# The last group of attention heads, in two parts by queries

## The chip, the cores and the metric

The kernel runs on all 8 cores of one Trainium2 chip (trn2). Each core computes a quarter of the queries of one of the two sequences and exchanges nothing with the others. The metric is the device time of the slowest core in microseconds; before, it was 299.9 us (median of three runs, 299.06 to 303.35).

## The reference

```python
x = L0_attn_x                                    # (2, 2048, 256)
x = x + 0.5 * ffn(layernorm(x))                  # 8 experts, 256 x 256 each
x = x + attention(layernorm(x))                  # 16 heads of 16
x = x + 0.5 * ffn(layernorm(x))

# ffn: gates = softmax(x Wr + br); out = sum over e of (gates_e > 0.5) * (x We_e + be_e)
# attention, after the projections of q, k and v:
scores = einsum('bhqd,bhkd->bhqk', q, k) * scale
scores = where(causal, -inf, scores)
out = einsum('bhqk,bhkd->bhqd', softmax(scores), v)
return out @ wo + bo
```

## The kernel before, in words

A core owns Q = 512 of the 2048 queries, 32 of every 128, so that causal masking costs every core the same. Its queries are 4 query tiles of 128 (`QT`), the keys 16 key tiles of 128 (`NT`). The 16 heads are 4 groups of 4 (`G`, `HG`), a group is two pairs of heads (`PAIRS`), and the steps of a group are these:

- **Maxima** ("max"). For each head, query tile a and key block c of 512 keys (c up to a): a product on PE into a bank of PSUM (L1086), which DVE reads to a maximum per query (L1481, or L1484 with the mask on the diagonal block). A group has 4 + 8 + 12 + 16 = 40 of these, of which the 16 of query tile 3 come last. The banks are a ring of three (`SHARED`, 4, 5 and 7), so PE waits when DVE is three behind. In groups 2 and 3 two heads sit in the two halves of the array's rows, and two maxima that stand side by side run at once.
- **Fold, turn, store.** "m_fold": DVE folds the maxima of a group and splits them in a high and a low part (L1538, L1541, POOL L787). "m_turn": PE turns them (L1207), DVE copies them to `mrow` (L1547), and the SP queue stores `mrow` in two rows of the queries (L614, semaphore `c_mst`), so that the scores come out with the maximum already taken off.
- **Scores and exponentials.** A unit is a set of key tiles whose columns fill a bank; for each unit and pair of heads, p: products for the two heads (L1221), the mask added by one more product each (L1225), and one exponential over both heads on ACT (L903). The two heads of a pair have banks 2p and 2p + 1, so the next scores of the same p wait for this exponential. Key tile j is seen only by queries from 32 j on (`OWN * j`). Groups 0 to 2 have 9 units: (0), (j, 16 - j) for j = 1 to 7, (8). The last group has 16 units, one for each key tile, 512 - 32 j columns wide.
- **Values** ("pv"): the four heads' products of the exponentials with v (L1238), added up in bank 6, two units behind the scores (`LAG`). After a group, ACT copies bank 6 (L924), PE turns it (L1247, "o_turn"), DVE divides by the sums.

In the last group this end is taken by query tiles: when key tiles up to 4 a + 3 are done, tile a is complete, and its own chain starts: "t_out" (ACT copy, L929), "t_turn" (L1254), "t_heads" (L1260), "t_proj" (L1269), the norm, "t_rows" (L1276), the router ("t_logits" L1283, "t_back" L1290, "t_gate", "t_mask" L1296), each with a turn on PE and a reader on ACT or DVE between; they use banks 4, 5 and 7 (`TILE_BANKS`), a bank being written again only once its last reader is done. t_turn waits for all maxima of the program to be read. Behind it stand the second ffn's products ("chunk", 6 products each, L1306, four banks in a ring) and DVE's weighted sums ("combine", L1371).

What sets the order is `attention_steps`: it lays all steps in one list, and each engine runs its own share of that list strictly in this order. A small planner keeps a clock per engine, charges costs written as constants (0.56 us of DVE per maximum) and puts maxima of later groups between scores and values (`fill`, `take`) as long as DVE's clock is less than 0.8 us ahead. All maxima of a group must stand before its first score. The steps of the last tiles (`stage`) are put in once no maxima are left.

Of the kernel before, what the change touches and what calls it, by code (L numbers as in the profile page):

```python
# [23 lines left out]
P = 128  # L24
# [59 lines left out]
Unit = namedtuple("Unit", "tiles width")  # L84


def key_units(g):

    pairs = [(0,)] + [(j, NT - j) for j in range(1, NT // 2)] + [(NT // 2,)]
    units = []
    for tiles in [(j,) for j in range(NT)] if g == G - 1 else pairs:
        placed, width = [], 0
        for j in tiles:
            placed.append((j, width))
            width += Q - OWN * j
        units.append(Unit(tuple(placed), width))  # L100
    return units


def attention_steps():
# [21 lines left out]
    for g in range(1, G):  # L126
        later += max_steps(g, range(QT)) + [("m_fold", g)]
# [29 lines left out]
    def fill(cost):  # L157
# [5 lines left out]
        if not later:  # L163
            stage()

    def values(g, i, unit):
# [4 lines left out]
        j = unit.tiles[0][0]  # L171
        if g == G - 1 and j % TPB == TPB - 1:
            order.append(("t_out", j // TPB))
            tiles.append((clock["pe"] + TILE_STAGES[0][1], 0, j // TPB))
# [95 lines left out]
def build_program(nc, shapes):  # L270
# [9 lines left out]
    with ExitStack() as ctx:  # L280
# [171 lines left out]
        fs = semaphores("fs", EXPERTS)  # L452
# [28 lines left out]
        c_mst = [sem(f"c_mst{g}") for g in range(G)]  # L481
# [31 lines left out]
        def first_columns(bank, unit):  # L513
# [4 lines left out]
            second = unit.tiles[1][1]  # L518
            return bank.rearrange("p (s c) -> p s c", c=OWN)[:, 0:second // OWN + 1:second // OWN, :]

        def nmax_view(g):
            return nmax[:, g % 2, :, :].rearrange("p (a e) t -> p a e t", e=2)

        def split_view(g, r):
            return mhl[:, g % 2, :, r, :, :].rearrange("p e a t -> p a e t")
# [28 lines left out]
        def _(sp):  # L554
# [42 lines left out]
            with sp.If(more_than_fast(sp)):  # L597
                sp.wait_ge(fs["scattered"], 16 * len(MORE_UNITS))
# [11 lines left out]
            def store_maxima(g, slot):  # L610
                sp.wait_ge(c_read, slot.n + 1)
                for y in range(2):
                    p0, m0 = HALF * y + ROWS, 2 * PAIRS * y
                    sp.dma_start(qs[g // 2][p0:p0 + 2, g % 2 * PAIRS:(g % 2 + 1) * PAIRS, y, :].bitcast(F32),  # L614
                                 mrow[m0:m0 + 2 * PAIRS, :].bitcast(F32)).then_inc(c_mst[g], 16)
# [11 lines left out]
            with sp.If(more_than_fast(sp)):  # L627
                sp.wait_ge(fs["moved"], 16 * len(MORE_UNITS))
# [16 lines left out]
        def _(pool):  # L645
# [57 lines left out]
            def moves(f, units):  # L703
                def gather(u, dst, table, name):
                    src, at = rows(table, units[u])
# [3 lines left out]
                for u in range(2):  # L709
                    gather(u, gxn, xn_d, "gathered")  # L710
                for u in range(2):
                    gather(u, gx, given["x"], "fetched")
                for u in range(len(units)):
                    inverse_root(f, u_mean_var[:, u % 2, 1:2], u_rstd[:, u % 2:u % 2 + 1], u, u + 1)
                    pool.wait_ge(f["xn2"], u + 1)
                    for src, table, done in ((xn2, xn_d, "scattered"), (gx, x1_d, "moved")):
                        dst, at = rows(table, units[u])
                        pool.indirect_dma_start(out=dst, out_offset=at, in_=src[:, u % 2, :], in_offset=None,
                                                bounds_check=S - 1, oob_is_err=False).then_inc(f[done], 16)
                    if u + 2 < len(units):  # L720
# [6 lines left out]
            with pool.If(more_than_fast(pool)):  # L727
                pool.wait_ge(ff["scattered"], 16 * len(FAST_UNITS))
                pool.wait_ge(ff["moved"], 16 * len(FAST_UNITS))
                moves(fs, MORE_UNITS)  # L730
                pool.wait_ge(fs["scattered"], 16 * len(MORE_UNITS))
                pool.wait_ge(fs["moved"], 16 * len(MORE_UNITS))
# [65 lines left out]
        def _(act):  # L798
# [23 lines left out]
            def experts_scalar(f, units):  # L822
                for u in range(units):
# [4 lines left out]
                    if u:  # L828
                        masks_scalar(f, u - 1)
                masks_scalar(f, units - 1)  # L830
# [11 lines left out]
            experts_scalar(ff, len(FAST_UNITS))  # L842
            with act.If(more_than_fast(act)):
                experts_scalar(fs, len(MORE_UNITS))
# [4 lines left out]
            with act.If(more_than_fast(act)):  # L849
                act.wait_ge(fs["moved"], 16 * len(MORE_UNITS))  # L850
# [47 lines left out]
            for e in STEPS:  # L898
# [26 lines left out]
                elif e[0] == "t_out":  # L925
                    a = e[1]
                    act.wait_ge(c_pv, count_pv(G - 1, TPB * a + TPB - 1))
# [28 lines left out]
        def _(pe):  # L956
# [38 lines left out]
            def experts_tensor(f, units, turn, x_of, ready):  # L995
# [11 lines left out]
                turn(0)  # L1007
# [683 lines left out]
```

## Time and profile before

| | |
|---|---|
| time, median of 3 runs | 299.9 us (299.06 to 303.35) |
| the profiled execution | 300.5 us, of which 299.0 us span |
| cores | spans 296.0 to 299.0 us, granted clock 0.953 to 0.963 |
| PE, DVE, ACT, POOL busy | 86%, 64%, 48%, 22% of the span |
| attention with its values, first to last value product | 152.2 to 261.2 us |
| second ffn, first product to end | 261.2 to 299.0 us |

The busy shares are means over stages. In the last third of the span DVE is busy in nine tenths of a slice up to some 226 us, and hardly until 261 us; PE shows nine tenths all the way, but its matmuls are pipelined and drawn longer than the array works on them. So the intervals between the starts of one kind of instruction say more here than busy time does.

### The profile page before, as it was taken

Reading aid. Unit: us, or ns where it says so; the run is one execution under the profiler, and the core shown is the slowest. Engines: PE = TensorE matmul, PEld = TensorE weight load, DVE = VectorE, ACT = ScalarE, POOL = GpSimd, SP = SyncE. Lnnn points to the kernel's source line nnn. Section 1 sums busy time; section 2 is a strip of 40 time slices with the busy share of each in tenths; the row PEclk is TensorE's granted clock in tenths of the full one; section 3 lists DMA queues with packets and bytes.
Section 4 is the critical chain, followed back from the end, with each engine's and each line's share of the span. In section 5 each row is a group of like instructions: output and inputs, shape, how many; then the busy total and the mean of one; then the engine's idle time right before and its main releaser. Section 6 shows DMA issues by size and latency. Waiting matters only on the chain.

```text
span 299.0 us, 4795 instructions; the slowest of 8 cores (296.0 to 299.0 us)
## 1 busy us (share of the span) xinstructions
PE 258.6 (86%) x1721; PEld 156.0 (52%) x1721; DVE 190.5 (64%) x498; ACT 144.2 (48%) x213; POOL 64.4 (22%) x96
## 2 busy tenths in 40 slices
PE   3779266929899998898999999999999999989995
PEld 1324124713566765476567655554455445666673
DVE  2580595640157779889888899998994012346874
ACT  0045600000768684687665545655558887522100
POOL 9830032140137564670000210000000001001000
PEclk9959969975999999999799999999999999999999
DMA  5999843016302200000410000000000000000000
GB/s 149 196 336 206 193 153 91 0 42 171 112 2 70 71 0 0 2 0 0 98 30 2 1 2 2 0 3 4 0 2 4 0 2 1 2 0 3 18 35 18
DMA packets 13211, 15.14 MB, mean 51 GB/s; under 512 B 1926, under 2 KB 10638, under 8 KB 13168
## 3 DMA queue, kind: packets, MB, share of 16 engines
q1 hardware_dynamic: 12800, 14.00, 18.2%
q0 software_dynamic: 384, 0.80, 0.9%
q8 instruction: 15, 0.25, 0.4%
q14 instruction: 12, 0.10, 0.1%
HBM read 11.70 MB, written 3.80 MB: 52 GB/s over the span
## 4 chain that ended last, share of the span: by engine, by line
PE 71%; DVE 13%; issue 5%; POOL 4%; ACT 3%; DMA 2%; POOLq 0%; DVEq 0%; ACTq 0%
PE psum L1086 12%; PE psum L1238 10%; PE psum L1221 8%; PE psum L1306 7%; PE psum L1003 4%; PE psum L988 3%; DVE pmax L1481 3%; PE psum L1142 2%; PE psum L1128 2%; PE psum L1162 2%; PE psum L1096 2%; PE psum L1097 2%; PE psum L960 2%; DVE unread_max L1484 2%; DMA gxn<-xn_d,idx 2%
## 5 line engine op out<-in xcount | busy, mean ns | idle before, releaser
L903 ACT ACTIVATE prob<-psum 128x1024 f32<-128x1024 f32 (+15 forms) x86 | 70.5, 846 | 41.3 <-PE psum L1225 40.3
L1086 PE MATMUL psum<-ks,qs 128*128 128x512 f32 (+1 forms) x160 | 61.5, 469 | 5.0 <-DVE pmax L1481 2.1
L1481 DVE TENSOR_REDUCE pmax<-psum 128x1 f32<-128x512 f32 x96 | 61.1, 684 | 6.3 <-PE psum L1086 5.9
L1221 PE MATMUL psum<-qs,ks 64*128 64x32 f32 (+24 forms) x256 | 43.4, 331 | 0.9 <-ACT prob L903 0.8
L1484 DVE CUSTOM_DVE_ANT_0 unread_max<-psum,mask_q 128x512 f32<-128x512 f32 x64 | 41.9, 685 | 3.3 <-PE psum L1086 2.8
L1086 PEld LDWEIGHTS psum<-ks,qs 128*128 128x128 f32 (+1 forms) x160 | 26.6, 189 | 21.0 <-issue 8.9
L1238 PE MATMUL psum<-prob,vg 128*17 128x512 f32 (+15 forms) x512 | 37.5, 396 | 0.0
L1221 PEld LDWEIGHTS psum<-qs,ks 64*128 64x128 f32 (+1 forms) x256 | 30.6, 188 | 13.0 <-ACT prob L903 6.6
L960 PE MATMUL psum<-before,ones_b 128*128 128x512 bf16 x50 | 17.3, 522 | 11.0 <-DMA xn_d<-xn,idx 6.4
L1306 PE MATMUL psum<-wet_r,ks 128*128 128x512 f32 x96 | 25.2, 407 | 0.0
L1225 PE MATMUL psum<-mask_right,mask_left 64*128 64x32 bf16 (+3 forms) x172 | 20.6, 194 | 0.0
L787 POOL TENSOR_TENSOR mhl<-nmax,mhl 128x16 f32<-128x16 f32 x4 | 0.9, 223 | 90.6 <-DVE mhl L1541 90.6
L1306 PEld LDWEIGHTS psum<-wet_r,ks 128*128 128x128 f32 x96 | 17.3, 189 | 4.5 <-issue 0.9
L1238 PEld LDWEIGHTS psum<-prob,vg 128*17 128x17 f32 x512 | 10.6, 96 | 14.7 <-issue 12.7
L960 PEld LDWEIGHTS psum<-before,ones_b 128*128 128x128 bf16 x50 | 6.1, 127 | 20.9 <-issue 14.4
L1508 DVE TENSOR_TENSOR vg<-psum,bv_s 128x256 f32<-128x256 f32 x16 | 6.0, 419 | 15.8 <-PE psum L1142 15.8
L1225 PEld LDWEIGHTS psum<-mask_right,mask_left 64*128 64x128 bf16 (+1 forms) x172 | 10.2, 95 | 5.4 <-issue 2.1
L684 POOL TENSOR_TENSOR rstd<-mean_var,eps_s 128x4 f32<-128x4 f32 (+1 forms) x8 | 1.8, 227 | 45.1 <-DVE mean_var L1577 42.0
L756 POOL TENSOR_TENSOR qs<-gel_q,qs 16x512 fp32r<-16x512 f32 x8 | 10.2, 1280 | 5.8 <-ACT qs L892 5.2
L1003 PE MATMUL psum<-wet_r,xh_a 128*128 128x512 f32 x32 | 10.5, 408 | 0.4 <-DVE xl_a L1390 0.4
L1331 DVE BATCH_NORM_STATS2 stats<-xs 128x6 f32<-128x256 f32 x16 | 5.6, 413 | 7.2 <-POOL sel L663 4.6
L1371 DVE SCALAR_TENSOR_TENSOR x_own<-psum,half_mask,x_own 128x256 f32<-128x256 f32 x16 | 7.7, 482 | 3.2 <-PE psum L1306 3.2
(200 smaller groups left out, 393.4 us busy)
## 6 DMA issues: line engine op xcount, KB each, us to landing
xs<-x_dram SPq DMA_DIRECT2D x4, 512.0 KB, 7.9
wet_s<-wet_dram SPq DMA_DIRECT2D x4, 512.0 KB, 14.5
xn_d<-xs SPq DMA_DIRECT2D x4, 512.0 KB, 10.1
xs<-xn_d SPq DMA_DIRECT2D x4, 512.0 KB, 7.1
cos_s<-cos_t_dram SPq DMA_DIRECT2D x4, 256.0 KB, 3.2
sin_s<-sin_t_dram SPq DMA_DIRECT2D x4, 256.0 KB, 3.9
x_d<-x_dram SPq DMA_DIRECT2D x1, 512.0 KB, 12.4
x_own<-x_d SPq DMA_DIRECT2D x4, 128.0 KB, 4.6
```

The lines of the kernel that those rows point to most:

```text
L756: pool.tensor_tensor(query, gel_q[rows, :, :], query.bitcast(F32), ALU.subtract).then_inc(bs["query"], 1)
L903: act.activation(prob[:, prob_slot(g, i), 2 * p:2 * p + 2, 0:unit.width], psum[:, 2 * p:2 * p + 2, 0:unit.width], ACT.Exp, scale=SCALE).th ...
L960: pe.matmul(psum[:, 7, :], ones_b[:, :], before[:, :].unsqueeze(1).to_broadcast([P, TPB, P]), start=True, stop=True)
L988: last = pe.matmul(psum[0:NE, 4 + n % 2, :], wrt_s[:, k, :], xnT_of(n)[:, k, :], start=(k == 0), stop=(k == KT - 1))
L1003: last = pe.matmul(psum[:, q % RING, :], x_of(u, x, k), wet_r[:, w, k, c * BLK:(c + 1) * BLK], start=(n == 0), stop=(n == 3 * KT - 1))
L1086: pe.matmul(psum[:, slot.bank, :], qpair(g, h // 2)[rows, h % 2, a * P:(a + 1) * P], kpair(g, h // 2)[rows, c * BLK:(c + 1) * BLK], start= ...
L1221: pe.matmul(psum[:, 2 * p + x, at:at + Q - OWN * j], kpair(g, p)[rows, j * P:(j + 1) * P], qpair(g, p)[rows, x, OWN * j:Q], start=(at == 0 ...
L1225: last = pe.matmul(first_columns(psum[:, 2 * p + x, :], unit), mask_left[rows, :], mask_right[rows, :].unsqueeze(1).to_broadcast([rows.sto ...
L1238: last = pe.matmul(psum[h * VW:h * VW + VC, 6, OWN * j:Q], vg[:, j, g * HG + h, :], prob[:, prob_slot(g, i), h, at:at + Q - OWN * j], star ...
L1306: last = pe.matmul(psum[:, q % RING_OWN, :], (xh_e, xl_e)[x][:, k, a * P:(a + 1) * P], wet_r[:, w, k, c * BLK:(c + 1) * BLK], start=(n == ...
L1481: dve.reduce_max(best, psum[:, slot.bank, :], AX_X).then_inc(c_read, 1)
L1484: dve.tensor_tensor_reduce(out=unread_max[:, slot.n % 2, :], in0=psum[:, slot.bank, :], in1=mask_q[:, :], scale=1.0, scalar=LOWEST, op0=AL ...
```

## The change

Three things, all in the last group (g = 3), and two of the planner's constants.

1. Its queries are split. The units of part one serve queries 0 to 383 (query tiles 0 to 2) with key tiles 0 to 11: (0), (1, 8), (2, 6), (3, 5), (4, 7, 10), (9, 11). Part two serves queries 384 to 511 (tile 3) with all 16 key tiles, four to a unit. There are 10 units in place of 16, and the same 4352 columns per head. The mask of the last group becomes one product for each head and key tile, as before.
2. Its maxima are folded, turned and stored in two steps (`FOLDS`): those of query tiles 0 to 2 before part one, those of tile 3 before part two. So 16 maxima of the group may stand beside part one. Fold, turn and store are there five times, not four.
3. Tiles 0, 1 and 2 are complete after units 3, 4 and 5, tile 3 after unit 9 (`TILE_DONE`).

The planner charges 0.60 us of DVE per maximum of groups 1 and 2 and 0.78 for group 3, not 0.56, and lets the steps of the last tiles in only when no turn is outstanding. The rest of the diff gives two sets of semaphores one name (the second set served a branch for more chosen rows that does not run with these inputs), and is cut below.

```diff
+Tile = namedtuple("Tile", "j at first end")
+FOLDS = tuple((g, range(QT)) for g in range(G - 1)) + ((G - 1, range(QT - 1)), (G - 1, range(QT - 1, QT)))
+LAST_TILES = ((0,), (1, 8), (2, 6), (3, 5), (4, 7, 10), (9, 11))
+TILE_DONE = {3: 0, 4: 1, 5: 2, 9: 3}
...
-    pairs = [(0,)] + [(j, NT - j) for j in range(1, NT // 2)] + [(NT // 2,)]
-    units = []
-    for tiles in [(j,) for j in range(NT)] if g == G - 1 else pairs:
+    def unit(tiles, first, end):
         placed, width = [], 0
         for j in tiles:
-            placed.append((j, width))
-            width += Q - OWN * j
-        units.append(Unit(tuple(placed), width))
-    return units
+            start = max(first, OWN * j)
+            placed.append(Tile(j, width, start, end))
+            width += end - start
+        return Unit(tuple(placed), width)
+
+    if g < G - 1:
+        return [unit(tiles, 0, Q) for tiles in [(0,)] + [(j, NT - j) for j in range(1, NT // 2)] + [(NT // 2,)]]
+    return ([unit(tiles, 0, Q - P) for tiles in LAST_TILES] +
+            [unit(range(j, j + TPB), Q - P, Q) for j in range(0, NT, TPB)])
...
-    for g in range(1, G):
-        later += max_steps(g, range(QT)) + [("m_fold", g)]
+    for f, (g, query_tiles) in list(enumerate(FOLDS))[1:]:
+        later += max_steps(g, query_tiles) + [("m_fold", f)]
...
-            clock["dve"] = max(clock["dve"], clock["pe"]) + 0.56
+            clock["dve"] = max(clock["dve"], clock["pe"]) + (0.60 if step[1] < G - 1 else 0.78)
...
-        if not later:
+        if not later and not turns and not outputs:
             stage()
...
-        if g == G - 1 and j % TPB == TPB - 1:
-            order.append(("t_out", j // TPB))
+        if g == G - 1 and i in TILE_DONE:
+            order.append(("t_out", TILE_DONE[i]))
...
+    def maxima_of(f):
+        while ("m_fold", f) in later:
+            take()
+        while turns and turns[0][1][1] <= f:
+            order.append(turns.pop(0)[1])
+
     for g in range(G):
-        while any(step[1] == g for step in later):
-            take()
-        while turns and turns[0][1][1] == g:
-            order.append(turns.pop(0)[1])
+        maxima_of(g)
         for i, unit in enumerate(key_units(g)):
+            if g == G - 1 and i == len(LAST_TILES):
+                maxima_of(G)
...
+                    if g == G - 1 and i == len(LAST_TILES) and p == 0:
+                        pe.wait_ge(c_mst[G], 16 * MSTORES)
...
-                        after(pe, c_osb, G - 1 + unit.tiles[0][0] // TPB)
+                        after(pe, c_osb, G - 1 + sum(done < i for done in TILE_DONE))
...
-                    for a in range(QT):
-                        dve.tensor_reduce(nmax[:, g % 2, :, a], pmax[:, g % 2, :, a, 0:a + 1], AX_X,
+                    for a in query_tiles:
+                        dve.tensor_reduce(nmax[:, f % 2, :, a], pmax[:, g % 2, :, a, 0:a + 1], AX_X,
```

Three places show what this makes of PE's order; in each the rows of before stand first. In the rows `ks,qs` are the operands of a maximum, `qs,ks` those of scores, `prob,vg` of values, and `osb`, `att`, `xn_e` those of the tile steps.

The first is PE in group 2, from the values of one unit to those of the next.

```order
L1238 MATMUL psum<-prob,vg 17x480 x4
L1238 MATMUL psum<-prob,vg 17x32 x4
L1086 MATMUL psum<-ks,qs 128x512 x2
L1221 MATMUL psum<-qs,ks 128x416 x2
L1221 MATMUL psum<-qs,ks 128x96 x2
L1225 MATMUL psum<-mask_right,mask_left 128x2x32 x2
L1086 MATMUL psum<-ks,qs 128x512 x2
L1221 MATMUL psum<-qs,ks 128x384 x2
L1221 MATMUL psum<-qs,ks 128x128 x2
L1225 MATMUL psum<-mask_right,mask_left 128x2x32 x2
L1086 MATMUL psum<-ks,qs 128x512
L1238 MATMUL psum<-prob,vg 17x448 x4
```

```order
L1265 MATMUL psum<-prob,vg 17x480 x4
L1265 MATMUL psum<-prob,vg 17x32 x4
L1099 MATMUL psum<-ks,qs 128x512 x2
L1238 MATMUL psum<-qs,ks 128x416 x2
L1238 MATMUL psum<-qs,ks 128x96 x2
L1245 MATMUL psum<-mask_right,mask_left 128x2x32 x2
L1238 MATMUL psum<-qs,ks 128x384 x2
L1238 MATMUL psum<-qs,ks 128x128 x2
L1245 MATMUL psum<-mask_right,mask_left 128x2x32 x2
L1099 MATMUL psum<-ks,qs 128x512
L1265 MATMUL psum<-prob,vg 17x448 x4
```

Two of the five maxima between the values have left; they stand later.

The second is PE in the last group, from one values step to the next but one: key tiles 6 and 7 before, the first units of part two after.

```order
L1238 MATMUL psum<-prob,vg 17x352 x4
L1221 MATMUL psum<-qs,ks 128x288 x2
L1225 MATMUL psum<-mask_right,mask_left 128x32 x2
L1269 MATMUL psum<-wo_s,attT 128x256 x2
L1221 MATMUL psum<-qs,ks 128x256 x2
L1225 MATMUL psum<-mask_right,mask_left 128x32 x2
L1238 MATMUL psum<-prob,vg 17x320 x4
L1221 MATMUL psum<-qs,ks 128x256 x2
```

```order
L1238 MATMUL psum<-qs,ks 128x128 x16
L1287 MATMUL psum<-ident,att 128x128 x2
L1265 MATMUL psum<-prob,vg 17x96 x4
L1265 MATMUL psum<-prob,vg 17x32 x4
L1281 MATMUL psum<-ident,osb 128x128
L1238 MATMUL psum<-qs,ks 128x128 x8
L1296 MATMUL psum<-wo_s,attT 128x256 x2
L1238 MATMUL psum<-qs,ks 128x128 x8
L1287 MATMUL psum<-ident,att 128x128 x2
L1265 MATMUL psum<-prob,vg 17x128 x16
```

The scores of part two are eight short products in a row for each unit and pair, without a mask except in the last unit.

The third is PE from the last values to the second chunk of the second ffn.

```order
L1238 MATMUL psum<-prob,vg 17x32 x4
L1306 MATMUL psum<-wet_r,ks 128x512 x6
L1260 MATMUL psum<-ident,att 128x128 x2
L1276 MATMUL psum<-ident,xn_e 128x128 x2
L1254 MATMUL psum<-ident,osb 128x128
L1306 MATMUL psum<-wet_r,ks 128x512 x6
```

```order
L1265 MATMUL psum<-prob,vg 17x32 x4
L1296 MATMUL psum<-wo_s,attT 128x256 x2
L1310 MATMUL psum<-unread_max,wrt_s 8x128 x2
L1303 MATMUL psum<-ident,xn_e 128x128 x2
L1333 MATMUL psum<-wet_r,ks 128x512 x6
L1281 MATMUL psum<-ident,osb 128x128
L1317 MATMUL psum<-ident,xnT_other 128x8
L1310 MATMUL psum<-unread_max,wrt_s 8x128 x2
L1333 MATMUL psum<-wet_r,ks 128x512 x6
```

Tile 2's projection, tile 0's logits and tile 1's rows now stand ahead of the first chunk; tile 0's turn back of the logits (L1317, `xnT_other`) and its mask have moved behind it.

## Rows read from the trace of the kernel before

**Rows 1.** Busy time by stretch: us from:to, length, then PE, PEld, DVE, ACT, POOL (instructions), clock.

```profile
188.60:237.40 48.80, 46.26 (x495) 24.92 (x494) 36.51 (x89) 31.84 (x36) 0.45 (x2) 1.00 0.01 2
237.40:261.20 23.80, 23.27 (x266) 12.31 (x263) 5.91 (x23) 17.65 (x39) 1.50 (x4) 1.00 0.01 2
261.20:295.20 34.00, 32.47 (x153) 22.42 (x141) 22.15 (x69) 5.29 (x19) 1.56 (x4) 1.00 0.04 12
```

**Rows 2.** Timeline of PE, values in group 1: start us, length us, engine, line, shape, count.

```profile
188.60 1.06 PE L1238 MATMUL psum<-prob,vg 128*17 128x480 f32 x16
...
195.31 1.06 PE L1238 MATMUL psum<-prob,vg 128*17 128x416 f32 x16
...
198.01 1.06 PE L1238 MATMUL psum<-prob,vg 128*17 128x384 f32 x16
```

**Rows 3.** Timeline of PE, values and the maxima's turn in group 2.

```profile
223.01 1.06 PE L1238 MATMUL psum<-prob,vg 128*17 128x448 f32 x16
...
225.29 1.06 PE L1238 MATMUL psum<-prob,vg 128*17 128x416 f32 x16
...
227.28 1.06 PE L1238 MATMUL psum<-prob,vg 128*17 128x384 f32 x16
...
228.27 0.60 PE L1207 MATMUL psum<-ident,mhl 128*8 128x128 f32 x4
```

**Rows 4.** Timeline, DVE reading maxima and PE waiting for it (in brackets: idle, releaser).

```profile
190.96 0.46 PE L1086 MATMUL psum<-ks,qs 64*128 64x512 f32 x1 [0.29 <-DVE pmax L1481]
...
207.53 2.48 DVE L1481 TENSOR_REDUCE pmax<-psum 128x1 f32<-128x512 f32 x4 [0.19 <-PE psum L1086]
```

**Rows 5.** Timeline, weight loads of scores, mask and the values behind them.

```profile
229.16 0.31 PEld L1221 LDWEIGHTS psum<-qs,ks 64*128 64x128 f32 x4
...
229.51 0.10 PEld L1225 LDWEIGHTS psum<-mask_right,mask_left 64*128 64x128 bf16 x2
...
229.65 0.13 PEld L1238 LDWEIGHTS psum<-prob,vg 128*17 128x17 f32 x8
...
259.21 0.21 PEld L1221 LDWEIGHTS psum<-qs,ks 64*128 64x128 f32 x2
...
259.49 0.13 PEld L1238 LDWEIGHTS psum<-prob,vg 128*17 128x17 f32 x8
```

**Rows 6.** Groups by line and shape: weight loads of the scores, busy us, mean ns.

```profile
L1221 PEld LDWEIGHTS psum<-qs,ks 64*128 64x128 f32 x192 | 19.0, 186 | 10.8 <-ACT prob L903 6.6 <-issue 3.1
```

**Rows 7.** Timeline, weight loads of values of 512, 96, and 64 + 32 columns, and what follows.

```profile
237.41 0.13 PEld L1238 LDWEIGHTS psum<-prob,vg 128*17 128x17 f32 x8
...
238.39 0.42 PEld L1247 LDWEIGHTS psum<-ident,osb 128*128 128x128 f32 x4 [0.85 <-issue]
...
259.77 0.14 PEld L1254 LDWEIGHTS psum<-ident,osb 128*128 128x128 f32 x1 [0.16 <-issue]
...
260.93 0.24 PEld L1238 LDWEIGHTS psum<-prob,vg 128*17 128x17 f32 x16
...
261.23 1.23 PEld L1306 LDWEIGHTS psum<-wet_r,ks 128*128 128x128 f32 x6
```

**Rows 8.** Timeline, steps of the last tiles and what they wait for.

```profile
247.57 0.38 ACT L934 COPY attT<-psum 128x256 f32<-128x256 f32 x1
...
248.03 0.73 PEld L1269 LDWEIGHTS psum<-wo_s,attT 128*128 128x128 f32 x4
...
263.67 0.41 PE L1276 MATMUL psum<-ident,xn_e 128*128 128x128 f32 x2 [0.55 <-ACT attT L934]
...
267.05 0.60 PE L1283 MATMUL psum<-unread_max,wrt_s 128*8 128x128 f32 x4 [0.61 <-DVE x_own L1573]
...
272.83 0.27 PE L1296 MATMUL psum<-ident,half_mask 128*8 128x128 f32 x1 [0.26 <-DVE half_mask L1595]
```

**Rows 9.** Timeline, the last store of maxima and the scores behind it.

```profile
229.62 1.25 SPq L614 DMA_DIRECT2D qs<-mrow  x2
...
232.99 0.47 PE L1221 MATMUL psum<-qs,ks 64*128 64x512 f32 x2
```

More of the change, by code:

```diff
@@ L517, in first_columns, with nmax_view, split_view @@
                 return bank[:, 0:OWN].unsqueeze(1)
[L518 removed]
+            second = unit.tiles[1].at
             return bank.rearrange("p (s c) -> p s c", c=OWN)[:, 0:second // OWN + 1:second // OWN, :]
[L521 to L525, printed above, removed]
+        def nmax_view(f):
+            return nmax[:, f % 2, :, :].rearrange("p (a e) t -> p a e t", e=2)
+        def split_view(f, r):
+            return mhl[:, f % 2, :, r, :, :].rearrange("p e a t -> p a e t")
         def kpair(g, p):
@@ L822, in experts_scalar @@
             def experts_scalar(f, units):
-                for u in range(units):
+                for u in units:
                     act.wait_ge(f["turned"], u + 1)
@@ L1005, in products @@
                     last.then_inc(f["chunk"], 1)
-                turn(0)
-                for u in range(units):
-                    if u + 1 < units:
+                turn(units[0])
+                for u in units:
+                    if u < units[-1]:
                         turn(u + 1)
@@ L1217, in _ @@
                     after(pe, c_exp, count_scores(g, i, p) - 2)
-                    for j, at in unit.tiles:
+                    masked = [tile.at for tile in unit.tiles if tile.first == OWN * tile.j]
+                    for tile in unit.tiles:
                         for x in range(2):
                             rows = slice(HALF * x, HALF * (x + 1)) if g in ROW_GROUPS else slice(0, P)
-                            pe.matmul(psum[:, 2 * p + x, at:at + Q - OWN * j], kpair(g, p)[rows, j * P:(j + 1) * P],
-                                      qpair(g, p)[rows, x, OWN * j:Q], start=(at == 0), stop=False, skip_group_check=True)
@@ L1223, in _ @@
-                    for x in range(2):
-                        rows = slice(HALF * x, HALF * (x + 1)) if g in ROW_GROUPS else slice(0, P)
-                        last = pe.matmul(first_columns(psum[:, 2 * p + x, :], unit), mask_left[rows, :],
-                                         mask_right[rows, :].unsqueeze(1).to_broadcast([rows.stop - rows.start, len(unit.tiles), OWN]),
-                                         start=False, stop=True, skip_group_check=True)
+                            last = pe.matmul(psum[:, 2 * p + x, tile.at:tile.at + tile.end - tile.first],
+                                             kpair(g, p)[rows, tile.j * P:(tile.j + 1) * P], qpair(g, p)[rows, x, tile.first:tile.end],
+                                             start=(tile.at == 0), stop=(not masked and tile is unit.tiles[-1]),
+                                             skip_group_check=True)
@@ L1391, in low @@
                                       xh_a[:, u % 2, :, :].bitcast(F32), ALU.subtract).then_inc(f["low"], 1)
-                masks(0)
-                low(0)
-                for u in range(len(units)):
-                    if u + 1 < len(units):
+                masks(units[0])
+                low(units[0])
+                for u in units:
+                    if u < units[-1]:
                         masks(u + 1)
```

97 lines of the change are left out of this document (56 added, 41 removed).

## The prediction, made before the changed kernel had run

> **What bounds it now.** I read the busy time by stretch first, then the timeline of PE by the starts of the value products, since one values step stands in every unit, then what ended each wait. From 188.6 us to the first values of the last group at 237.4 us [rows 1], the units are not alike. In group 1, with five maxima between one values step and the next, two intervals take 6.71 us, 3.35 each; with four, 2.70 [rows 2]. In group 2 the last interval with three takes 2.28, and with none 1.99 [rows 3]. So readings cost 0.65 each at the top and about 0.1 at the bottom: at five, DVE sets the pace (five readings of 0.62 are 3.1 us [rows 4], and PE stands before a maximum until DVE has read a bank [rows 4]); at three or fewer, PE's own work does. After the last maximum DVE does little: 5.91 us in the 23.8 of the last group [rows 1]. DVE is thus a bound for about two groups and idle in the third. Behind 261.2 us PE is the bound again, with DVE at 22 of 34 us [rows 1].
>
> **The change, part by part.** The sums are made against the profiled execution, 300.5 us, which stands 0.6 above the median of 299.9.
>
> *Maxima spread over more units.* The order holds 56 readings in the 17 intervals from group 1's second values to the last group's first, where before there were 52, because four have left the intervals ahead. Before, nine of the 17 hold five, one four, one three and six none; now three hold five and fourteen hold three (one of them two). Three at 3.35 are 10.1. For an interval of three the row says 2.28, and 2.70 for four is the upper bound; I take 2.4, near the first, since the only difference is that the third reading now stands alone in front of the values, not between scores. Fourteen are 33.6. To these come two turns of maxima at 0.6 [rows 3] and the turn of group 1's output, the same four turns, at 0.6: 1.8; and three joined units whose masks are apart, 0.14 each [rows 5], 0.4. Sum 45.9 against 48.8: **2.9 us less**. The four readings that left the intervals ahead are worth between 0.1 and 0.65 each; in group 0, where heads use all rows of the array, PE weighs more, so I take the middle, 0.33: **1.3 less**. All 160 readings are done by the last group's first values, so nothing of them is left behind.
>
> *Scores of the last group.* One tile of 32 columns takes 0.28 from its first load to the values' load, mask included, and a unit of 512 columns in two tiles 0.49 [rows 5]: 0.44 ns a column, 0.27 for a unit, 0.14 of it the mask. Per pair of heads before: 16 x 0.27 + 4352 x 0.44 ns = 6.2. After: ten first loads at 0.13, 16 masks at 0.14, the same columns, and 18 further tiles. One pair of loads takes 0.21 and two pairs 0.31 [rows 5], so a further tile costs up to 0.10 where its columns don't hide it; I take 0.06, as long tiles hide it. That is 1.3 + 2.2 + 1.9 + 1.1 = 6.5; for both pairs **0.6 more**. A unit of four tiles of 128 comes to 0.56 without mask.
>
> *Values.* 512 columns take 0.98, 96 take 0.28: 0.12 and 1.68 ns a column; 64 and 32 together take 0.30, so a further tile costs 0.02 [rows 7]. Before 16 x 0.12, after 10 x 0.12 and 18 x 0.02: **0.35 less**.
>
> *A fifth fold, turn and store.* The turn is 0.6 on PE: **0.6 more**. The fold lies on DVE, which is then idle; POOL has nothing else. On SP's queue two stores are added, behind the earlier ones and ahead of the outputs, which come with the second ffn's end. What can be late is the first score of part two, which now waits for the store. Before, 4.7 us lay between the last turn's start (228.27) and the scores that need its store (232.99) [rows 3, 9], and the store was not what they waited for. Now the turn, two values steps and four scores lie between, 0.6 + 2.0 + 1.8 = 4.4 us. At most 0.3 is exposed; I take none. If it is, all of PE's queue stands behind it.
>
> *Tiles 0 to 2 complete within three units.* Their steps move; each costs PE what it did, so what is ahead of the first chunk (tile 2's projection, tile 1's rows) is saved behind it, and tile 0's mask the other way round. What is new are waits. ACT has 17.65 us of work in 23.8 [rows 1], and its exponentials are now long: tile 0's copy between heads and projection stands behind two of them, 0.9 each by the mean (31.84 us over 36 instructions [rows 1]); before, behind a shorter one, it came at 247.57 and the projection's loads at 248.03 [rows 8]. And tile 0's logits stand right behind tile 2's projection, in the same bank, as they did for tile 1 at 0.61 [rows 8]. Two waits of 0.6: **1.2 more**. Behind the first chunk four waits stood before, the first 0.55 and the last 0.26 [rows 8]; the new order has four of the kind too (the turn back of tile 0's logits behind tile 3's turn, tile 2's rows behind tile 3's heads, its logits behind tile 3's projection, tile 1's mask behind DVE): **no change**. Tile 0's mask comes later, but the sums that need it may wait until four banks are full, past the fourth chunk.
>
> Sum: -2.9 - 1.3 + 0.6 - 0.35 + 0.6 + 1.2 = -2.15, so 298.3 us for an execution like the profiled one and **297.8 us** as a median.
>
> **The rivals.**
>
> *A, slower: weight loads pace the short tiles.* A load of 128 columns takes 186 ns [rows 6], a product of 128 columns streams in 56. If the eight loads of a four-tile score ran in turn it would take 1.5 us, not 0.56: eight times 0.93 is 7.4, **305.2 us**. It decides from 0.82 us a score on: there the gain is gone. Against it: four loads ended within 0.31 [rows 5], 78 ns each. But no row has more than four in a line.
> The Trainium skill ("TensorE: Matmul & The Clock Gate", section "LDWEIGHTS (loading the stationary operand)") says that a load's time goes with its columns, 128 / 1.2 = 107 ns, whatever the rows it fills. Eight in turn would be 0.86 us by that, and the time about 300.2: no gain. The rows 5 show less than that, as loads for the two halves of the rows run side by side.
>
> *B, faster: nothing waits.* The intervals of three cost 2.28 as in the row (-1.7), the two waits ahead of the chunks don't come (-1.2), and those behind them, some 2 us before, go too, because rows and projections of all tiles are further along: 297.8 - 4.9 = **292.9 us**. For it: DVE will be free when each step asks. Against: three of the four pairs of steps share a bank by the order itself.
>
> *C, no gain: the tile steps bunch.* Three tiles run through the same three banks and the same ACT within 10 us, behind full exponentials. Were each of their six copies on ACT to hold PE up by 0.6, not two of them, 2.4 are added: **300.2 us**, no change. For it: two exponentials of 0.9 a unit fill most of PE's 1.99 in an interval without maxima [rows 1, 3], so ACT has little slack. Against: in the units where they fall PE has two four-tile scores and four-tile values more to do, 1.1 and 1.0 us by the prices above, beside the steps.
>
> **How the numbers follow.** Forecast 0.53, A 0.09, B 0.22, C 0.16. Range: the low end takes B whole, 292.9; the high end takes the interval of three at 2.70 (14 x 0.3 = 4.2), which also covers C: 302.0. A's full price is left out, with the edge of B. About 2% is what a measurement of this kernel can tell from no change: 293.9 and 305.9. Faster by more: most of B, 0.18. Slower by more: only A with a late store on top, 0.04. The rest 0.78.
>
> **What would show it.** In the changed trace: values steps of group 2 at 2.3 to 2.5 us apart; the last group's first values near 233 us, not 237.4; four-tile scores at 0.5 to 0.65 from load to next load; the first chunk within a microsecond of 261 us; the stretch from there to the last value of DVE shorter by the 1.4 us of steps done ahead. A is right if loads of part two stand end to end at 0.19; C if PE's waits for ACT copies come to over 3 us; B if the last chunk starts before 286 us. The prediction is wrong at its root if group 2's intervals stay above 2.7, as then DVE or ACT, not PE, paces three readings.

## The result, and the profile after

The changed kernel took **298.7 us** (median of 20 executions, 296.28 to 302.81) beside 300.86 us for the kernel before (20 executions): a ratio of 0.9921, 95% interval 0.9892 to 0.995, some 2.4 us less. This ratio and those below take only fast executions, as in some executions of any kernel here a lower granted clock makes the time longer. The forecast was 297.8 us, 2.15 below the kernel before. The size came out; three of the terms that it was added up from did not: the spread of the maxima, the scores and the tail.

The profiled execution of after is one of 297.55 us; core 6 is the slowest, 295.4 us. A core enters the attention anywhere from 147 to 156 us after its first instruction, so stretches are compared within a core, from the first values step of group 0 on. First the busy time of core 6 by stretch: from, to, length, then PE, weight loads, DVE, ACT, POOL (instructions), granted clock as a share of 2.4 GHz, DMA.

```profile
185.85:201.35 15.50, 15.05 (x164) 8.52 (x163) 14.39 (x39) 9.54 (x11) 0.22 (x1) 1.00 0.01 2
201.35:205.20 3.85, 2.52 (x28) 1.28 (x28) 2.37 (x5) 1.20 (x3) 0.00 (x0) 1.00 0.03 9
205.20:209.15 3.95, 3.95 (x31) 1.90 (x30) 1.99 (x4) 1.79 (x3) 0.00 (x0) 0.57 0.00 0
209.15:211.09 1.94, 1.94 (x24) 1.19 (x23) 1.55 (x5) 1.94 (x4) 0.00 (x0) 1.00 0.00 0
211.09:232.89 21.80, 21.80 (x269) 12.36 (x268) 18.21 (x40) 16.51 (x20) 0.22 (x1) 1.00 0.01 2
232.89:257.80 24.91, 23.79 (x406) 16.74 (x406) 8.12 (x27) 16.51 (x27) 1.88 (x6) 1.00 0.01 2
257.80:295.40 37.60, 31.32 (x137) 21.63 (x136) 23.30 (x74) 5.10 (x19) 1.39 (x4) 0.98 0.04 15
```

The first five lines answer to the first line of [rows 1], the sixth to its second: group 1's second values to the last group's first took 48.80 us and now take 47.04, and the last group 24.91 for 23.80. The third line is the surprise: in 3.95 us the granted clock is 0.57, that is the lower of its two levels most of the time, where the stretch before had 1.00 throughout. The line above it says what came first: 3.85 us with PE busy for 2.52.

For the eight cores of this profile and of the one before I took the starts of the values steps, of the first chunk, and the end; the differences, median over cores, in us; (g, i) stands for the values of group g's unit i, both counted from 0:

```
                         (0,0) to (1,1)  to (3,0)  to first chunk  to the end    sum
before                        36.37        48.79        23.82         37.79    146.8
after                         34.96        47.03        24.92         37.66    144.6
after, forecast of terms      35.1         45.9         27.3          36.4     144.6
```

(The forecast's terms: -1.3; -2.9; 0.6 - 0.35 + 0.6 + 1.2 for the last group, with 1.4 of steps moved into it; -1.4 for the tail.) The sums agree, the parts don't: the spread gained less by 1.1, the last group lost less by 2.3, the tail gained less by 1.3.

What answers to [rows 2, 3]: the timeline of PE, values steps (start us, length us), where all intervals hold three or two readings.

```profile
214.24 1.06 PE L1265 MATMUL psum<-prob,vg 128*17 128x480 f32 x16
216.59 1.06 PE L1265 MATMUL psum<-prob,vg 128*17 128x448 f32 x16
218.95 1.06 PE L1265 MATMUL psum<-prob,vg 128*17 128x416 f32 x16
221.18 1.06 PE L1265 MATMUL psum<-prob,vg 128*17 128x384 f32 x16
...
232.89 0.84 PE L1265 MATMUL psum<-prob,vg 128*17 128x384 f32 x8
```

Three readings take 2.35 and 2.36 us, two 2.23, where five took 3.35: the order's spread works as forecast. The loss lies ahead of it. The groups of the page, with the idle time ahead of them and its main releaser:

```profile
L1238 PE MATMUL psum<-qs,ks 64*128 64x128 f32 (+24 forms) x304 | 40.9, 308 | 1.6 <-DMA qs<-mrow 1.3
L1099 PE MATMUL psum<-ks,qs 128*128 128x512 f32 (+1 forms) x160 | 61.6, 471 | 3.5 <-DVE pmax L1508 1.1
```

1.3 of the scores' 1.6 us of idle time are a wait for a DMA, the store of maxima; [rows 9] had a store that nothing waited for. The timeline of all engines shows which one (in brackets idle time and releaser):

```profile
200.16 0.60 PE L1220 MATMUL psum<-ident,mhl 128*8 128x128 f32 x4
201.15 0.67 DVE L1575 CAST mrow<-psum 8x512 fp32r<-8x512 f32 x1
201.85 1.25 SPq L627 DMA_DIRECT2D qs<-mrow  x2
204.41 0.50 PE L1238 MATMUL psum<-qs,ks 64*128 64x512 f32 x2 [1.32 <-DMA qs<-mrow]
```

It is not the new, fifth store but that of **group 2**, in the middle of group 1: the turn of its maxima, DVE's copy, the store, and the first scores of group 2, 4.25 us from first to last, with too little between. Before, 6.1 us lay there (core 6):

```profile
200.48 0.60 PE L1207 MATMUL psum<-ident,mhl 128*8 128x128 f32 x4 [0.20 <-DVE pmax L1484]
206.59 0.70 PE L1221 MATMUL psum<-qs,ks 64*128 64x512 f32 x2
```

The planner's higher price for a reading (0.60 for 0.56) moved group 2's fold and turn one unit back; its first scores stand where they stood.

### The profile page after: what moved, and what is told of

Same layout as the page of the kernel before. It is cut to its first block, busy times and chain, and to the rows that moved or that the text cites. A ratio compares the mean times of both kernels' runs of the same rounds, so it can differ in the third digit from the quotient of the medians.

```text
span 294.9 us, 5069 instructions; the slowest of 8 cores (291.5 to 295.4 us)
## 1 busy us (share of the span) xinstructions
PE 256.8 (87%) x1869; PEld 158.9 (54%) x1869; DVE 192.6 (65%) x500; ACT 141.5 (48%) x201; POOL 64.6 (22%) x97
## 4 chain that ended last, share of the span: by engine, by line
PE 73%; DVE 12%; issue 5%; POOL 4%; DMA 3%; ACT 3%; POOLq 0%; DVEq 0%; ACTq 0%; SPq 0%
PE psum L1099 13%; PE psum L1265 11%; PE psum L1238 8%; PE psum L1333 7%; PE psum L1016 4%; PE psum L1001 3%; PE psum L1155 2%; PE psum L1141 2%; PE psum L1175 2%; PE psum L1109 2%; PE psum L1110 2%; PE psum L973 2%; PE psum L1296 1%; PE psum L982 1%; DMA gxn<-xn_d,idx 1%
## 5 line engine op out<-in xcount | busy, mean ns | idle before, releaser
L916 ACT ACTIVATE prob<-psum 128x1024 f32<-128x1024 f32 (+5 forms) x74 | 67.7, 956 | 39.3 <-PE psum L1245 33.0
L1238 PE MATMUL psum<-qs,ks 64*128 64x128 f32 (+24 forms) x304 | 41.0, 308 | 1.5 <-DMA qs<-mrow 1.3
L1265 PE MATMUL psum<-prob,vg 128*17 128x128 f32 (+15 forms) x608 | 37.2, 366 | 0.0
L1238 PEld LDWEIGHTS psum<-qs,ks 64*128 64x128 f32 (+1 forms) x304 | 32.9, 192 | 7.7 <-issue 2.2
L973 PE MATMUL psum<-before,ones_b 128*128 128x512 bf16 x50 | 19.1, 565 | 11.0 <-DMA xn_d<-xn,idx 6.4
L1265 PEld LDWEIGHTS psum<-prob,vg 128*17 128x17 f32 x608 | 13.9, 97 | 18.3 <-issue 14.7
L1245 PE MATMUL psum<-mask_right,mask_left 64*128 64x64 bf16 (+3 forms) x108 | 13.8, 199 | 0.0
L924 ACT ACTIVATE ks<-psum,cols_s 128x1024 fp32r<-128x1024 f32 x8 | 8.8, 1114 | 1.7 <-PE psum L1110 1.7
L867 ACT COPY xnT<-psum 128x1024 f32<-128x1024 f32 x2 | 2.0, 1014 | 15.6 <-PE psum L1086 15.6
L1523 DVE SCALAR_TENSOR_TENSOR by_cos<-psum,br_s,cos_s 128x512 f32<-128x512 f32 (+1 forms) x8 | 4.4, 551 | 7.6 <-PE psum L1125 5.7
```

The costliest lines, as they stand in the source:

```text
L916: act.activation(prob[:, prob_slot(g, i), 2 * p:2 * p + 2, 0:unit.width], psum[:, 2 * p:2 * p + 2, 0:unit.width], ACT.Exp, scale=SCALE).th ...
L973: pe.matmul(psum[:, 7, :], ones_b[:, :], before[:, :].unsqueeze(1).to_broadcast([P, TPB, P]), start=True, stop=True)
L1238: last = pe.matmul(psum[:, 2 * p + x, tile.at:tile.at + tile.end - tile.first], kpair(g, p)[rows, tile.j * P:(tile.j + 1) * P], qpair(g, p ...
L1245: last = pe.matmul(first_columns(psum[:, 2 * p + x, :], unit), mask_left[rows, :], mask_right[rows, :].unsqueeze(1).to_broadcast([rows.sto ...
L1265: last = pe.matmul(psum[h * VW:h * VW + VC, 6, cols], vg[:, tile.j, g * HG + h, :], prob[:, prob_slot(g, i), h, tile.at:tile.at + tile.end ...
```

## The experiments

Every run is set against the kernel before on the same chip, as a ratio with its 95% interval. On these chips the kernel before took 302.1 to 302.4 us.

### The turn somewhat sooner, and a unit sooner

The first edits the planner's pause between fold and turn, the second the price of a reading in groups 1 and 2.

```
-            turns.append((clock["dve"] + 1.5, ("m_turn", step[1])))
+            turns.append((clock["dve"] + 0.9, ("m_turn", step[1])))
```
```
-            ... + (0.60 if step[1] < G - 1 else 0.78)
+            ... + (0.56 if step[1] < G - 1 else 0.78)
```

> One change to the changed kernel: the planner lets a turn of maxima stand 0.9 us behind its fold instead of 1.5, so that group 2's turn comes right behind the values of unit (1, 5), one score and one maximum sooner (some 0.85 us); the number of readings in each interval stays. Theory S (group 2's first scores wait for the store of the maxima, 4.3 us behind the turn's start, and the granted clock halves behind that wait): the wait of 1.3 us shrinks to 0.3 to 0.6, the clock stays at its upper level there, the two intervals in front of the values of (1, 7) and (1, 8) fall from 3.84 and 3.94 to about 2.6 and 2.4 by the core's median, and the time by 0.9 (the wait alone) to 2.4 us (with the clock), to about 296.5 us. Rival D (VectorE paces these intervals; the wait only shows where PE stands): the two intervals stay above 3.3 each, and the time at 298.7.

> One number of the changed kernel: the planner counts a reading of groups 1 and 2 with 0.56 again, one of group 3 with 0.78 as before. Group 2's fold and turn come a whole unit sooner (some 6 us ahead of the scores that need the store); group 0's last intervals hold five readings again instead of four (three more readings from (0, 0) to (1, 1)), and behind them fewer. Theory S: no wait for the store and no fall of the clock, 2.8 us less on most cores; (0, 0) to (1, 1) goes back from 35.0 to 36.4 us, 1.4 more, and the intervals with 5, 3 and 3 readings that become 3, 2 and 1 give 1.2: in sum some 2.5 less, 296.2 us. Rival D: what group 0 takes back is not given again, 299 to 300 us.

The first took 298.23 us, ratio **0.9877** (0.9817 to 0.9938); the second 296.72, **0.9798** (0.975 to 0.9845). The first's timeline on core 0, and its stretch between the values of (1, 7) and (1, 8), which on after's core 6 had 0.57 in the column of the clock:

```profile
202.07 0.60 PE L1220 MATMUL psum<-ident,mhl 128*8 128x128 f32 x4
203.61 1.25 SPq L627 DMA_DIRECT2D qs<-mrow  x2
206.18 0.50 PE L1238 MATMUL psum<-qs,ks 64*128 64x512 f32 x2 [0.82 <-DMA qs<-mrow]
```
```profile
207.00:209.40 2.40, 2.40 (x34) 1.22 (x37) 1.61 (x4) 1.42 (x2) 0.00 (x0) 1.00 0.00 0
```

The wait shrank by 0.5 us, less than I expected (0.3 to 0.6 should have been left, 0.82 was), since the scores come sooner too. The clock stays at its upper level there, on all eight cores. The interval to (1, 7) fell from 3.84 to 3.34, that to (1, 8) from 3.94 to 2.37, by the cores' median: 0.5 by the shorter wait, and **1.57 by the clock behind it**. Some of the 1.57 comes back: on the five cores of after whose clock fell the next interval takes 1.94 to 1.99 us, on the other three 2.19 to 2.21, and from (1, 1) to (3, 0) the five take 47.03 to 47.12, the three 45.71 to 45.74. In the end the clock costs 1.3 us. Rival D, that DVE sets these intervals, had both above 3.3: the first is at 3.34 by the wait that is left, the second refutes it. The time alone does not decide, as this run's interval overlaps that of the changed kernel.

With the turn a whole unit sooner nothing waits. Core 7, the store's issue and the scores that need it, then the stretches from (1, 6) to (1, 7) and on to group 2's first values:

```profile
204.25 1.25 SPq L627 DMA_DIRECT2D qs<-mrow  x2
207.62 0.48 PE L1238 MATMUL psum<-qs,ks 64*128 64x512 f32 x2
```
```profile
206.10:208.40 2.30, 2.30 (x31) 1.10 (x31) 1.94 (x6) 1.68 (x4) 0.00 (x0) 1.00 0.01 4
208.40:213.00 4.60, 4.60 (x57) 2.45 (x60) 4.22 (x9) 3.75 (x6) 0.00 (x0) 1.00 0.00 0
```

(1, 1) to (3, 0) took 42.75 us on the median core, 4.3 less than after and 6.0 less than before; (0, 0) to (1, 1) went back to 36.38, as expected. Of the 4.3 us the stall is 2.6, 1.3 of wait and 1.3 of clock; the other 1.7 goes with the four readings that stand ahead of (1, 1) again, where they cost 1.4. So the 1.4 us that the change saved ahead of (1, 1) came back behind it, and the stall of 1.3 to 2.6 us came on top.

### The two halves of the change alone

Without the spread: the split of the last group, all readings at 0.56. Without the split: the kernel before, with group 3's readings at 0.64.

```
 after:  - (0.60 if step[1] < G - 1 else 0.78)   + 0.56
 before: - 0.56                                  + (0.56 if step[1] < G - 1 else 0.64)
```

> The changed kernel with the planner's old price of 0.56 for all readings: the last group is split, but maxima stand five to a unit again and all end before unit (2, 4). Theory S with the terms as the trace gives them: the way from (0, 0) to the last group's first values is that of the kernel before, 85.2 us, with no wait for a store; the last group's 24.9 us against 23.8 remain, and the tail stays: about 1 us over the kernel before, 301.5 to 302. By the forecast's own terms for the last group (2.05 more) it would be 302.9. Rival E (the split itself gains, by joined tiles): 299.5 or less.

> The kernel before with one number changed: a reading of group 3 counts 0.64 instead of 0.56, so that its maxima stand four to a unit instead of five and end two units later; the last group is not split. One score stands between group 3's turn and its first scores. Theory S: the intervals from (1, 4) on give 4 us less by the prices of five, four and three readings (3.35, 2.70, 2.3), and the wait for the store, 4.3 us from the turn's start less 1.2 of turn and score, takes 3 us and 1.5 more by the clock behind it: 300 to 302 us, no gain, with a DMA wait of about 3 us ahead of the last group's first scores. Rival F (a store is hidden by other work; the split was not needed for the spread): 296 to 297.5 us, the wait under 1 us.

Split alone: 303.85 us, ratio **1.0029** (0.9994 to 1.0064); its stretches are 36.38, 49.39, 24.33 and 37.65, 147.8 in sum, 1.0 over the kernel before, as expected, and rival E falls. The parts are not those expected: the fifth turn lies ahead of (3, 0) here, so that the second stretch has 0.6 more than before and the last group only 0.5. By itself the split gains nothing.

Spread alone: 303.44 us, ratio **1.004** (1.0004 to 1.0077), a little slower. Group 3's store has but one score between turn and need; core 2, timeline and then the stretches from (2, 6) to (2, 7) and on to (2, 8):

```profile
230.71 0.60 PE L1207 MATMUL psum<-ident,mhl 128*8 128x128 f32 x4
232.06 1.25 SPq L614 DMA_DIRECT2D qs<-mrow  x2
234.62 0.55 PE L1221 MATMUL psum<-qs,ks 64*128 64x512 f32 x2 [2.96 <-DMA qs<-mrow]
```
```profile
229.72:235.15 5.43, 2.47 (x33) 1.26 (x29) 0.68 (x1) 1.83 (x3) 0.20 (x1) 0.98 0.01 3
235.15:238.40 3.25, 3.25 (x28) 1.28 (x24) 0.00 (x0) 1.55 (x2) 0.00 (x0) 0.51 0.00 0
```

PE waited 2.94 to 2.96 us and then ran at the lower clock, on all eight cores, as theory S had it; rival F falls. What the spread gains goes into the store. So at these prices each part needs the other: without the split the last group's scores need all of the maxima, and there is no unit left beside which tile 3's could be read. Whether a smaller spread, with more than one score behind the turn, gains without the split was not run.

### The changed kernel again

> The changed kernel itself, beside the others on one chip. Theory S: 2.5 us over the kernel that differs in group 2's price alone, which gave 0.980 of the kernel before, so 0.988 to 0.992 of it; the first scores of group 2 wait 1.2 to 1.4 us for the store on every core, and the granted clock falls to half behind it on most. Rival (the earlier gain of that kernel is chance between chips): a ratio under 0.985.

300.33 us, ratio **0.9945** (0.9908 to 0.9981). The wait was 1.31 to 1.33 us on all eight cores; the granted clock fell behind it on four of them (in the first profile on five), where I had expected most. The ratio lies above the 0.988 to 0.992 that I expected, which its interval still reaches, and its interval is clear of 0.985. The three kernels with the turn a unit sooner that ran on this chip have 0.979 to 0.982 (below), so the gain of that turn is not one of chips.

### The tail: units of two tiles, steps of one bank apart

In the tail PE waits more than before. The timelines of PE behind the last group's first values, all rows with a wait over 0.2 us; in [rows 8] the three last are before's in the tail.

```profile
236.85 0.53 PE L1238 MATMUL psum<-qs,ks 64*128 64x256 f32 x6 [0.23 <-ACT prob L916]
...
245.81 1.13 PE L1296 MATMUL psum<-wo_s,attT 128*128 128x256 f32 x4 [0.29 <-ACT attT L947]
...
257.10 0.60 PE L1310 MATMUL psum<-unread_max,wrt_s 128*8 128x128 f32 x4 [0.61 <-DVE x_own L1601]
...
260.21 0.20 PE L1317 MATMUL psum<-ident,xnT_other 8*128 8x8 f32 x1 [0.63 <-DVE att L1594]
...
263.30 0.41 PE L1303 MATMUL psum<-ident,xn_e 128*128 128x128 f32 x2 [0.40 <-ACT attT L947]
...
266.58 0.60 PE L1310 MATMUL psum<-unread_max,wrt_s 128*8 128x128 f32 x4 [0.61 <-DVE x_own L1601]
...
269.49 0.27 PE L1323 MATMUL psum<-ident,half_mask 128*8 128x128 f32 x1 [0.55 <-DVE gate L1372]
...
278.95 1.64 PE L1333 MATMUL psum<-wet_r,ks 128*128 128x512 f32 x6 [0.66 <-DVE xn_e L1394]
```

Behind the first chunk (257.80) five waits come to 2.85 us; before, three came to 1.42 [rows 8]. Four edits on top of the kernel with the turn a unit sooner test whether these waits hold the tail: part two in eight units of two tiles; a pause of 0.6 or 0.3 us, planned, between the end of a tile step and the next step in the same bank, another step being taken meanwhile; and two tiles with 0.3.

```
-            [unit(range(j, j + TPB), Q - P, Q) for j in range(0, NT, TPB)])
+            [unit(range(j, j + 2), Q - P, Q) for j in range(0, NT, 2)])
```
```
-        tiles.sort()
-        if not tiles or tiles[0][0] > clock["pe"]:
+        ready = [t for t in sorted(tiles) if max(t[0], held.get(TILE_BANKS.get(TILE_STAGES[t[1]][0]), 0.0)) <= clock["pe"]]
+        if not ready:
...
+        if name in TILE_BANKS:
+            held[TILE_BANKS[name]] = clock["pe"] + cost + 0.3
```

> Group 2's turn a unit sooner as in the run before with that change; and part two of the last group in eight units of two key tiles instead of four units of four. By the forecast's prices four more units cost 0.4 us for values and 0.6 for scores, both pairs of heads together, 1.0 in all; their eight more exponentials fall beside PE. The tile steps of tiles 0 to 2 then lie nearly all ahead of the first chunk, between more units. Theory T (the tail keeps its length only because five of its steps stand right behind a step of the same bank or behind VectorE, 2.85 us of waits on PE against 1.42 before; the steps themselves cost what they did): ahead of the last chunks the waits fall under 1.5 us, and from the last group's first values to the end it takes 62.3 + 1.0 - 1.4 or less, some 61.9 us, time 296 to 297. Rival B (the last group is set by its count of units: scores, values and exponentials, no slack between): 63.3 us or more, time 297.5 to 298. Rival A of the forecast (weight loads pace the four-tile scores): the two-tile units take half the time each, no change by them.

> Group 2's turn a unit sooner, and the planner takes a tile step only when 0.6 us have passed since the end of the last step in the same bank, and another step meanwhile: logits of tile 0 then stand behind the first chunk, tile 0's turn back behind the second, tile 0's mask behind the fourth; the units stay. Theory T: three or four of the five waits of 0.4 to 0.66 us in the tail go, from the last group's first values to the end 62.3 - 1.5 = 60.8 us, time 295.2. Rival C (the time of the tail hangs on tile 0's way to the sums: what is put later there comes back as a wait of the fifth chunk for a bank): the wait for the sums grows from 0.66 to 2 us or more and the stretch stays at 62 or above, time 296.5 or more.

> As the run with 0.6 us between two steps of one bank, with 0.3: tile 0's turn back comes behind the second chunk too, but ahead of tile 3's heads, and rows of tile 0 stay where they were. Theory T: 61.0 to 61.4 us from the last group's first values to the end, 295.5. Rival C: 62 or above.

> Group 2's turn a unit sooner, part two in eight units of two key tiles, and 0.3 us between two steps of one bank. Theory T: of the 1.6 us that PE waited in the tail of the run with eight units most goes, and from the last group's first values to the end it takes 59.8 to 60.3 us (60.4 with four units and the same spacing), the time some 295. Rival C: tile 3's turn, now behind the third chunk, comes late for its own chunks, and the last chunks wait 1 us or more for its rows: 61 us or more.

```
on top of the sooner turn   us       ratio    95% interval      (3,0) to first chunk   to the end    both
nothing more                296.72   0.9798   0.975 to 0.9845          24.68              37.66      62.3
two tiles a unit            297.25   0.9819   0.9771 to 0.9867         27.12              34.10      61.2
0.6 us between              296.05   0.9793   0.975 to 0.9837          23.56              38.48      62.0
0.3 us between              295.65   0.9789   0.9741 to 0.9837         23.33              37.04      60.4
two tiles, 0.3 us           293.74   0.9731   0.9679 to 0.9782         27.13              32.46      59.6
```

What PE waited for behind the last group's first values (in total, times, longest), in this order of 0.6 us between steps, of 0.3, and of the last kernel:

```profile
PE psum L1336 <- DVE xn_e L1397: 1.5, 2, 0.8
PE psum L1336 <- DVE xn_e L1401: 0.5, 1, 0.5
PE psum L1345 <- ACT maskT L969: 0.5, 1, 0.5
```
```profile
PE psum L1336 <- DVE xn_e L1397: 0.6, 1, 0.6
PE psum L1336 <- DVE xn_e L1401: 0.6, 1, 0.6
PE psum L1326 <- DVE half_mask L1626: 0.5, 1, 0.5
```
```profile
PE psum L1290 <- ACT attT L950: 0.3, 1, 0.3
```

With 0.6 rival C was right, though by the clock: the waits for a bank go, but tile 0's gate comes late and the chunks' ring (L1336) waits 2.0 us for the sums on the core shown, which kept its clock. On six cores of eight the granted clock fell in the tail, and the stretch stayed at 62; on the two others it took 61.2, and the time, 296.05, is under the 296.5 that C asked for. With 0.3 theory T was right, with 60.4 us below its own 61.0 to 61.4. Two tiles a unit cost as forecast (by line, from load to load: scores 0.7 more, values 0.4, for 1.0 forecast without masks), and gave more back: 61.2 in sum, where some 61.9 was expected, although its waits, 1.6 us, stayed above the 1.5 of theory T; its time did not show it: the granted clock fell in the tail on three cores, and the interval is as wide as the difference. Together PE has one wait of 0.3 us left, and the tail none; 59.6 us is 0.2 below the 59.8 to 60.3 of theory T. This kernel, **2.7% under the one before** and with an interval clear of both of the changed one's, is the shortest of the study; its interval overlaps those of the other four in the table, and only the stretches tell it from them.

## Why the prediction came out, step by step

**Readings ahead, -1.3.** Right: 1.41 by the cores' median. It was won by letting group 2's maxima end a unit later, and that was not followed to its end.

**The spread, -2.9.** The price of five readings and the idea were right, two terms not. The interval of three was taken at 2.4 and measures 2.18 to 2.37, and 1.96 at the end of group 2; the kernel with the turn somewhat sooner has 45.23 us from (1, 1) to (3, 0), 0.82 of it a wait, so without a wait the change's own order takes some 44.4, not 45.9, near the 44.2 that rival B had for this term. The forecast left out the other: **the turn of group 2's maxima moved a unit towards the scores that need its store**, 1.32 us of wait on every core and, in the end, 1.3 of clock on about half. The step that failed is "what can be late is the first score of part two": I asked for the distance of the store that was added, and not for those of the stores whose turns were moved. The order showed it, and [rows 9] gave the measure.

**The store of part two, 0.** The value is right, with less room than was thought: between turn (237.39) and scores (241.06) lie 3.67 us, not 4.4, under the 4.25 of group 2's chain, and yet the scores waited for no DMA. DVE was free, so its copy stood 0.64 us behind the turn's start, for 0.99 in group 2, and the store moves 2 KB in each of its transfers, for 8 KB there; 2.33 us behind its issue (238.73) the scores ran. The forecast had named neither. The last reading ended on DVE 1.0 us behind the last group's first values, not ahead of them; nothing waited for it.

**Scores, +0.6.** Wrong in sign. By line, from each weight load to the next, scores and masks of the last group behind the values of (3, 0) took 9.22 us before and 8.48 after (by the median core; some 0.3 of the difference because three masks fewer lie in this stretch). The price of a four-tile score was right, 0.47 to 0.60 from its first load to the next load for 0.56 (the forecast's own terms add up to 0.54), but a mask was taken at 0.14 [rows 5], where now many stand together:

```profile
249.09 0.52 PEld L1238 LDWEIGHTS psum<-qs,ks 64*128 64x128 f32 x8
...
251.22 0.17 PEld L1252 LDWEIGHTS psum<-mask_right,mask_left 64*128 64x128 bf16 x8
```

Eight loads, for four masks in two heads each, take 0.17 us: in this stretch 1.54 us go to 24 masks, 0.06 each, where the forecast's price gives 3.4 for them.

**Values, -0.35, and the turn, +0.6.** Right: 8.91 to 8.52, and 0.53.

**Two waits of 0.6.** Both came at the places named, as 0.29 (tile 0's projection for its copy on ACT) and 0.61 (tile 0's logits behind tile 2's projection). The first chunk came 2.3 us sooner than by the forecast's terms, counted from the first values (24.9 for 27.3): 1.3 of it are the scores, some 0.45 the waits of this stretch (1.12 us in all for 0.37 before, so 0.75 more and not 1.2), and the rest is not put down to a step. "Within a microsecond of 261" missed.

**The tail: no change of waits, 1.4 shorter.** Wrong: 0.13 shorter. The steps moved ahead did leave the tail; five waits in place of three took 1.43 us back. Four of them stand at the four places that the forecast named, but it took them to cost what the waits before had cost, and they are 2.19 us, not 1.42: tile 1's mask waits 0.55 where the like of it had waited 0.26, and tile 0's turn back adds 0.63. The fifth, 0.66 of the ninth chunk for the sums, was given nothing; that tile 0's mask and with it the sums come later had been put down as harmless. Tile 0's first sum stands 9.9 us behind the first chunk, for 4.3 before. The fifth chunk indeed waited for nothing, but the ninth needs tile 1's sums, which DVE reached late, after 1.20 us of waiting for tile 3's logits.

**The rivals.** A fell: eight loads of 64 rows take 0.52 us, 65 ns each, the next load stands 0.60 behind, under A's 0.82. The loads for the two halves of the rows start within 4 ns of each other, and such pairs stand 0.11 us apart. The Trainium skill ("TensorE: Matmul & The Clock Gate", section "LDWEIGHTS (loading the stationary operand)") has the time of a load go with its 128 columns, 107 ns, and for eight loads in turn that gives an estimate of 0.86 us. The spacing of the pairs agrees with the page; what fell is "in turn". C fell as put: waits for ACT's copies are 0.29 and 0.40 us, not 3; what bunches does so behind DVE and the banks. B did not come here, but its terms were there to be had: without the stall the spread takes 44.4 us, and the last kernel of the study, with its further edits, has one wait of 0.3 us left.

So the total stood by luck: gains that were sized too small (about 1.5 on the spread, 1.3 on the scores, 1.0 on the rest of the last group) met two losses that were given nothing (the stall of group 2, 1.3 to 2.6, and the tail's waits, 1.4).

## What to carry to other kernels

When the price in a planner changes, list every hand-over that goes round by a DMA (turn, copy, store, use), not only new ones, and compare its distance before and after with the chain's measured length, here 4.25 us in group 2. Count a wait of TensorE at more than its length where the granted clock falls behind it. Steps of one bank in a row cost about half a microsecond each here; taking another step between them is free only until the consumer of the first is the late one.

## What the runs showed of the hardware

A wait of 1.3 us was enough for the lower level of the clock behind it on five cores of eight in one profile and on four in the other, of 2.96 us on all eight, of 0.82 on none. Behind 1.3 us it cost 1.57 us in the interval that followed and 1.3 in the end, as much as the wait itself. The length of one wait does not tell it alone: in the tail the clock fell on three cores of eight behind three waits of 0.43 to 0.62 us (two tiles a unit), on six behind 0.49 and 0.83 (0.6 us between steps), and in the kernel before on one core of eight behind 0.37. The Trainium skill ("TensorE: Matmul & The Clock Gate", section "HAM oscillation — how this bites in real kernels") tells of this pattern, a wait for a DMA and a slow tile behind it, with waits of 3 to 5 us in its example. The trace agrees on the pattern, with a shorter wait: 1.3 us did it.

From the start of a store's issue on SP to the scores that waited for it lie 2.56 us in the changed kernel, 2.57 with the turn somewhat sooner, 2.56 in the spread alone: 1.25 of it is the issue of the two transfers.
